# Moving a graph block's linear attention out of its per-tile steps: all tiles in the first thirteen steps, kept over the transposed input

## What was changed

The tile's query, divisor and attention output leave the steps. They become "ticks", one for each tile and one more; 8, 7, 5, 5, 4, 4, 4, 3, 2, 2, 2, 2, 2 of them stand at the end of the first thirteen steps. On PE they stand between the start of the next tile's sum and its rest, and each adds at most one group of edges. A tick's result, with the residual and the output bias in it, overwrites the tile's part of `xts`, as `base`; its share of the gate goes into `xgs`. PE adds the bias as a product with a row of ones in the bank `pD`.

The sums are copied unscaled from the bank, both halves in one operation; PE turns and joins them by two matmuls for each half of the columns, the second with an identity scaled by 1/2048. The scaling by the degree moves behind the projection. Loads of the residual follow the ticks, the first thirteen steps are written out rather than looped, the degrees are read from the copy behind the node's output, and `finite` takes the mask of the experts' output.

```diff
+TICKS_OF = (8, 7, 5, 5, 4, 4, 4, 3, 2, 2, 2, 2, 2)
+base = xts[:, :, :, :].rearrange("p t k n -> p t (k n)")
 # scalar engine
-                a.activation(ss, pA[:, 0:D], ACT.Copy, scale=rdeg[:, 0:1]).then_inc(S["ah_ok"], 1)
+                a.activation(ss, pA[:, :], ACT.Copy).then_inc(S["ah_ok"], 1)
+            def tick(i):
+                a.wait_ge(S["d_ps"], i + 1)
+                a.sem_inc(S["act_hold"], 1)
+                a.activation(dn, pT[:, 0:D], ACT.Identity, bias=eps[:, 1:2]).then_inc(S["dn_ok"], 1)
+                if not isinstance(i, int) or i + 1 < NT:
+                    query(i + 1)
 # PE
+                def attend():
+                    for m in range(DK):
+                        pe.matmul(pD[:, 0:GW], qn[:, m * P:(m + 1) * P], ms[:, m, :], start=(m == 0), stop=False)
+                    pe.matmul(pD[:, 0:D], tri[0:1, :], bob[0:1, :], start=False, stop=True).then_inc(S["o_ps"], 1)
+                def tick(i):
+                    inner = not isinstance(i, int)
+                    if inner or i < NT:
+                        pe.wait_ge(S["qf_ok"], i + 1)
+                        pe.sem_inc(S["pe_hold"], 1)
+                        divisor()
+                    if inner or i + 1 < NT:
+                        query(i + 1)
+                    if inner or i >= 2:
+                        pe.wait_ge(S["xo_ok"], i - 1)
+                        pe.sem_inc(S["pe_hold"], 1)
...
+                    if inner or i >= 1:
+                        attend()
+                    sum_some()
 # project_sum
-                    for m in range(DK):
-                        ins = pe.matmul(pX[:, 0:GW], qn[:, m * P:(m + 1) * P], ms[:, m, :], start=False, stop=(m == DK - 1))
 # turn_sums
-                        ins = pe.transpose(pT[:, k * P:(k + 1) * P], ss[:, k * P:(k + 1) * P], ident[:, :])
+                        pe.matmul(pT[:, k * P:(k + 1) * P], ss[:, k * P:(k + 1) * P], ident[:, :], start=True, stop=False)
+                        ins = pe.matmul(pT[:, k * P:(k + 1) * P], ss[:, D + k * P:D + (k + 1) * P], ident_lo[:, :], start=False, stop=True)
 # step, PE
-                    if inner or t < NT:
-                        pe.wait_ge(S["qf_ok"], t + 1)
-                        pe.sem_inc(S["pe_hold"], 1)
-                        if inner or t + 1 < NT:
-                            query(t + 1)
-                        divisor(t).then_inc(S["qd_ps"], 1)
...
                         sum_start(load_span(t + 1))
+                        if not inner and t < ATT:
+                            ticks_of(t)
                         sum_rest()
 # vector engine
+                def result(i):
...
+                    k.mark(v.tensor_tensor(xgs[:, i, :], pD[:, D:GW], xgs[:, i, :], ALU.add))
+                    v.tensor_tensor(base[:, i, :], pD[:, 0:D], xres, ALU.add).then_inc(S["xo_ok"], 1)
+                def tick(i):
+                    inner = not isinstance(i, int)
+                    if inner or i < NT:
+                        shares(i)
+                    if inner or i + 1 < NT:
+                        queries(i + 1)
+                    if inner or i >= 1:
+                        result(i - 1)
-                    v.tensor_tensor(rows_sb[:, t % RB, 0:D], pX[:, 0:D], tb, ALU.add).then_inc(S["x1_ok"], 1)
+                    v.scalar_tensor_tensor(rows_sb[:, t % RB, 0:D], pX[:, 0:D], rdeg[:, 0:1], base[:, t, :], ALU.mult, ALU.add).then_inc(S["x1_ok"], 1)
 # step, vector engine
-                        degrees(t)
                     if inner or t + 1 < NT:
                         next_tile(t)
-                    if inner or t < NT:
-                        combine(t)
                     if inner or 1 <= t <= NT:
                         node_out(t - 1)
+                    if inner or t < NT:
+                        degrees(t)
...
-                    if inner or t < NT:
-                        shares(t)
-                    if inner or t + 1 < NT:
-                        queries(t + 1)
-                    if inner or t < NT:
-                        residual(t)
                     if inner or 1 <= t <= NT:
                         route(t - 1)
                     if job:
                         post(t - T0 - 1)
+                    if not inner and t < ATT:
+                        ticks_of(t)
```

More of the change, by code:

```diff
@@ L67 @@
 JB = 4
+TICKS_OF = (8, 7, 5, 5, 4, 4, 4, 3, 2, 2, 2, 2, 2)
+TICK0 = [sum(TICKS_OF[:t]) for t in range(len(TICKS_OF) + 1)]
+ATT = len(TICKS_OF)
+assert TICK0[-1] == NT + 1 and ATT > T0 + 1
 FB = 4
@@ L349, in _, with load_res @@
             sp.dma_start(xres, x_t[0, :, :]).then_inc(S["xr_in"], 16)
-            def load_res(t, last=False):
-                sp.wait_ge(S["tb_ok"], t)
+            def load_res(i, last=False):
+                sp.wait_ge(S["xo_ok"], i)
                 hold(sp, "sp_hold")
@@ L357, in load_res, with load_res_of @@
                 else:
-                    sp.dma_start(xres, x_t[bass.ds(t, 1), :, :].rearrange("t p d -> p (t d)")).then_inc(S["xr_in"], 16)
+                    sp.dma_start(xres, x_t[bass.ds(i, 1), :, :].rearrange("t p d -> p (t d)")).then_inc(S["xr_in"], 16)
+            def load_res_of(t):
+                lo, hi = max(TICK0[t], 1), min(TICK0[t + 1], NT - 1)
+                if lo < hi:
+                    with sp.Fori(lo, hi) as i:
+                        load_res(i)
+                if TICK0[t] <= NT - 1 < TICK0[t + 1]:
+                    load_res(NT - 1, True)
             def store_x1(t, last=False):
@@ L425, in step @@
                     load_out(t)
+                if isinstance(t, int) and t < ATT:
+                    load_res_of(t)
                 if not isinstance(t, int) or 1 <= t <= NT:
                     stored(t - 1)
-            step(0, False, False, False, True)
-            with sp.Fori(1, T0 - 2) as t:
+            for t in range(T0 - 2):
                 step(t, False, False, False, True)
@@ L434, in _ @@
             step(T0, True, True, "first")
-            with sp.Fori(T0 + 1, NT - 2) as t:
+            for t in range(T0 + 1, ATT):
+                step(t)
+            with sp.Fori(ATT, NT - 2) as t:
                 step(t)
@@ L676, in ready, with query @@
             def ready(t):
-                a.wait_ge(S["rdeg_ok"], t + 1)
+                a.wait_ge(S["agg_done"], t + 1)
                 a.sem_inc(S["act_hold"], 1)
-                a.activation(ss, pA[:, 0:D], ACT.Copy, scale=rdeg[:, 0:1]).then_inc(S["ah_ok"], 1)
[L682 to L687, removed]
+                if not isinstance(t, int) or t > 0:
+                    a.wait_ge(S["rdeg_ok"], t)
                     a.sem_inc(S["act_hold"], 1)
-                    a.wait_ge(S["qd_ps"], t + 1)
+                a.activation(ss, pA[:, :], ACT.Copy).then_inc(S["ah_ok"], 1)
+            def query(i):
+                a.wait_ge(S["q_ps"], i + 1)
+                a.sem_inc(S["act_hold"], 1)
                 for out_, f in ((qr, ACT.Relu), (qe, ACT.Exp)):
@@ L693, in query, with ticks_of @@
                 ins.then_inc(S["qe_ok"], 1)
-            def divisor(t):
-                a.wait_ge(S["qd_ps"], t + 2)
-                a.activation(qn, pQ[:, D:2 * D], ACT.Identity, bias=eps[:, 1:2]).then_inc(S["dn_ok"], 1)
+            def tick(i):
+                a.wait_ge(S["d_ps"], i + 1)
+                a.sem_inc(S["act_hold"], 1)
+                a.activation(dn, pT[:, 0:D], ACT.Identity, bias=eps[:, 1:2]).then_inc(S["dn_ok"], 1)
+                if not isinstance(i, int) or i + 1 < NT:
+                    query(i + 1)
+            def ticks_of(t):
+                lo, hi = TICK0[t], min(TICK0[t + 1], NT - 1)
+                if lo < hi:
+                    with a.Fori(lo, hi) as i:
+                        tick(i)
+                if lo <= NT - 1 < TICK0[t + 1]:
+                    tick(NT - 1)
             def deviation(t):
@@ L760, in step @@
                     softmax(t - 1)
+                if not inner and t < ATT:
+                    ticks_of(t)
             query(0)
-            step(0, False, False, False)
-            with a.Fori(1, T0 - 1) as t:
+            for t in range(T0 - 1):
                 step(t, False, False, False)
@@ L767, in _ @@
             step(T0, True, True, False)
-            with a.Fori(T0 + 1, NT - 1) as t:
+            for t in range(T0 + 1, ATT):
+                step(t)
+            with a.Fori(ATT, NT - 1) as t:
                 step(t)
@@ L926, in sum_rest, with query @@
                     pe.reg_mov(at_r, last)
-                def query(t):
+                def query(i):
                     for m in range(DK):
@@ L932, in query @@
                             ins = pe.matmul(pQ[:, m * P:(m + 1) * P], wqs[:, k, m * P:(m + 1) * P],
-                                            xts[:, bass.ds(t, 1), k, :].rearrange("p t n -> p (t n)"),
+                                            xts[:, bass.ds(i, 1), k, :].rearrange("p t n -> p (t n)"),
                                             start=(k == 0), stop=(k == DK - 1))
```

(93 more changed lines are left out.)

68 lines of the change are left out of this document (30 added, 38 removed).

## The computation

```python
# x: (6250, 256) f32; src, dst: (100000,), dst sorted; dst = 6250 * u**2, so low nodes have most edges
xn = layernorm(x)
Wh = xn @ W + b
summed = segment_sum(Wh[src], dst, 6250)
deg = segment_sum(ones(100000), dst, 6250)
h_gnn = summed / maximum(deg, 1)[:, None]
q, k, v = elu(xn @ wq + bq) + 1, elu(xn @ wk + bk) + 1, xn @ wv + bv   # 8 heads of 32
kv, k_sum = einsum('lhd,lhe->hde', k, v), k.sum(0)
h_mix = (einsum('lhd,hde->lhe', q, kv) / (einsum('lhd,hd->lh', q, k_sum) + 1e-6)) @ wo + bo
x1 = x + h_gnn + h_mix
# x1 normalized, gate, softmax, argmax over 8 experts (capacity 977), then
# relu(x @ w1[e] + b1[e]) @ w2[e] + b2[e], times the probability, nan_to_num, added to x1
out = x1 + ffn(layernorm(x1))
```

## Baseline

| what | value |
|---|---|
| time, median of 3 runs | 1489.97 us (1486.41 to 1491.74) |
| the profiled execution | 1488.93 us, span 1487.2 us |
| busy PE / vector / scalar / GpSimd | 1086.4 (73%) / 817.5 (55%) / 550.0 (37%) / 916.3 us (62%) |
| 784 gathers on GpSimd | 764.1 us, 975 ns each, 313.0 us idle before them |
| 49 reciprocals of the divisors, vector | 85.9 us, 1753 ns each |
| query products on PE (pQ from xts, wqs) | 57.8 us, 392 records |
| attention products on PE (pX from shared) | 59.8 us, 196 records |
| chain that ended last | issue 27%, POOL 24%, DVE 18%, PE 13% |

### One profiled run, no edit

The page is one execution under the profiler, slowest core; times in us unless marked ns, Lnnn a source line. Parts: engine busy times, 40 slices in busy tenths (PEclk is TensorE's granted clock), DMA queues, the critical chain, the costliest instruction groups (busy, mean ns, idle before and its releaser), DMA issues.

```text
span 1487.2 us, 32776 instructions
## 1 busy us (share of the span) xinstructions
PE 1086.4 (73%) x5569; PEld 754.3 (51%) x5570; DVE 817.5 (55%) x2765; ACT 550.0 (37%) x1458; POOL 916.3 (62%) x967
## 2 busy tenths in 40 slices
PE   2669877455445547677878787888888888888896
PEld 2346544122122215445646566666666656666885
DVE  5954432232244434556657676777777677777443
ACT  2832211011021123334434444545444555455342
POOL 3546777777777776777677776667667657611111
PEclk9999996565576777899899999999999999999998
DMA  7484333443444464555455554555655545534452
GB/s 244 146 242 138 104 104 105 132 135 108 131 137 132 141 191 142 143 174 184 135 177 179 174 169 151 179 171 174 188 180 187 186 156 181 160 105 130 149 179 88
DMA packets 143360, 231.62 MB, mean 156 GB/s; under 512 B 29824, under 2 KB 87329, under 8 KB 143248
## 3 DMA queue, kind: packets, MB, share of 16 engines
q0 software_dynamic: 42896, 115.65, 26.0%
q1 hardware_dynamic: 99118, 114.27, 24.7%
q10 hardware_dynamic: 1234, 0.66, 0.2%
HBM read 197.40 MB, written 35.08 MB: 156 GB/s over the span
## 4 chain that ended last, share of the span: by engine, by line
issue 27%; POOL 24%; DVE 18%; PE 13%; DVEq 6%; DMA 4%; POOLq 3%; ACT 3%; SPq 1%; ACTq 0%; PEldq 0%
POOL shared L570 24%; PE pY L977 4%; PE pH L986 3%; DVE shared L1355 3%; PE pA L888 2%; DMA shared<-table,idx 2%; DVEq L1310 1%; DMA shared<-in_L_ffn_b_dram 1%; DVEq L1305 1%; PE pH L868 1%; DVE shared L1457 1%; DVE shared L1464 1%; DVE stats L1396 1%; DVE shared L1469 1%; DVE shared L1357 1%
## 5 line engine op out<-in xcount | busy, mean ns | idle before, releaser
L570 POOL DMA_INDIRECT shared<-table,idx x784 | 764.1, 975 | 313.0 <-issue 270.7
L888 PE MATMUL pA<-shared,onehot 128*128 x976 | 322.3, 444 | 274.0 <-POOLq L550 190.2
L888 PEld LDWEIGHTS pA<-shared,onehot 128*128 x976 | 98.5, 101 | 485.6 <-issue 415.0
L1297 DVE TENSOR_TENSOR onehot<-tile_iota,dst_t 128x512 f32 x244 | 160.1, 695 | 159.4 <-PE pA L888 125.2
L977 PE MATMUL pY<-w2s,shared 128*128 x864 | 201.6, 388 | 7.5 <-issue 4.5
L986 PEld LDWEIGHTS pH<-shared 128*128 128x128 f32 x1728 | 201.4, 192 | 2.7
L986 PE MATMUL pH<-shared 128*128 128x128 f32 x1728 | 201.7, 275 | 0.0
L977 PEld LDWEIGHTS pY<-w2s,shared 128*128 128x128 f32 x864 | 163.8, 195 | 30.0 <-issue 9.1
L680 ACT ACTIVATE shared<-pA,rdeg 128x256 f32<-128x256 f32 x49 | 23.2, 473 | 406.0 <-DVE rdeg L1367 406.0
L737 ACT ACTIVATE shared<-pH,b1s 128x128 f32<-128x128 f32 x432 | 120.4, 374 | 67.1 <-PE pH L986 55.6
L510 POOL DMA_INDIRECT out_dram<-shared,jtok x54 | 55.1, 1020 | 110.7 <-issue 110.7
(11 more groups left out here) (245 smaller groups left out, 1501.8 us busy)
## 6 DMA issues: line engine op xcount, KB each, us to landing
shared<-in_L_ffn_w_dram SPq DMA_DIRECT2D x108, 512.0 KB
shared<-table,idx POOLq DMA_INDIRECT x784
w2s<-in_L_ffn_w_dram SPq DMA_DIRECT2D x8, 1024.0 KB, 6.5
rows<-rows_sb SPq DMA_DIRECT2D x7, 1040.0 KB, 15.0
shared<-rows SPq DMA_DIRECT2D x54, 130.0 KB
shared<-in_L_ffn_b_dram SPq DMA_DIRECT2D x54, 128.0 KB
shared<-in_x_dram SPq DMA_DIRECT2D x12, 512.0 KB, 8.7
table<-w2s SPq DMA_DIRECT2D x12, 512.0 KB, 3.0
```

The lines of the kernel that those rows point to most:

```text
L570: g.indirect_dma_start(gathered[:, s * G + j, :], None, table[:, :], bass.IndirectOffsetOnAxis(ap=idx[:, q * G + j:q * G + j + 1], axis=0) ...
L888: m = pe.matmul(pA[:, :], onehot[:, n % OQ, j, :], gathered[:, (f % RQ) * G + j, :], start=False, stop=final and j == G - 1)
L1297: v.tensor_tensor(onehot[:, n % OQ, :, :], tile_iota[:, :].rearrange("p (a n) -> p a n", a=1).broadcast_to([P, G, P]), dst_t[:, bass.ds(ch ...
```

## A guess before measuring

The prediction took GpSimd's gathers to bound the kernel until roughly 700 us and the vector engine the late stage. Savings of 40 us in 27 late steps and 10 us behind the last gather gave 1440 us, range 1414 to 1466.

## On the chip

New time over old: 0.9766, so faster.

The changed kernel takes 1454.68 us (median of 4 runs, 1452.42 to 1458.72) where the kernel before takes 1490.81 us beside it: a ratio of 0.9766, 95% interval 0.9737 to 0.9796. It is 2.3% faster.

What follows compares the result with a forecast made beforehand.

Steps and rivals of the forecast that it cites:

- The length of a late step: Late stage: 16.5 us a step after the change, from 18.2 us, with GpSimd's gathers and scatters (16.1 us) as the next limit.
- The two other limits: Late steps of the changed kernel: PE needs about 14 us a step and the vector engine 14 us.
- not by 4 us: Late steps: the vector engine loses near 3.5 us of work a step, 4 us with the waits.
- Where the time is saved: Late stage: 40 us from about 820 to 1300 us, and 10 us in steps behind the last gather.
- the reading that the vector engine held the gathers back: Late stage: only 56 gathers go out in 100 us, and the chain that ends last runs through the vector engine.
- 27 steps from 820 us: Late stage from about 820 to 1300 us: 27 steps save 1.5 us each, 40 us.
- four further steps: Behind the last gather, free of GpSimd: four steps save 2.5 us each, 10 us.
- The moved work: Gather-bound stage: 49 rounds of some 5 to 6 us, about 270 us in 450 us, mostly hidden.
- The danger that was named: First thirteen steps: rounds of 9 us fill the ring, gathers stall, some 80 us lost, 1515 us; chance of slower 0.05.
- The price of the doubled transposes: PE in each step: eight records of 0.275 us replace two transposes of 0.27 us, so PE pays back 1.65 us.

## Looking back

### Why the prediction held for the time, and failed on where the gain lies

**The main cause.** The attention's work on the vector engine bound the late steps. With it gone, the steps from tile 24 to 46 fell from 18.02 to 16.54 us, 32.6 us of the 34.7 us by which the span shrank. In the kernel before the chain that ended last stays on the vector engine from 916 to 1357 us; in the changed kernel it has no piece of that engine from 958 to 1327 us. With only the 1.75 us reciprocal of each step replaced by a 0.35 us operation in the kernel before, the span fell from 1487.2 to 1461.7 us, which shows the cause directly; that chain has no piece of the vector engine left from 909 to 1334 us. With the joining of the halves put back on the vector engine and the attention left moved, the kernel took 1451.85 us against 1454.68 us for the whole change: the joining on PE has no part in the gain that the spread of these runs, 10 us, would show.

**The length of a late step came out right, partly by luck.** The prediction took 16.5 us, from 10.2 gathers and two scatters of GpSimd at 1.32 us each. Measured: 16.54 us from tile 24 to 46. But this is the mean of 17.39 us to tile 36 and 15.52 us behind it, and the chain has GpSimd only in the first part (958 to 1042 us and 1105 to 1145 us). From 1145 to 1327 us the chain is PE's alone, 15.35 us a step: with the scatter of expert rows taken off GpSimd the ten steps to tile 46 still took 15.69 us.

**The two other limits lay higher than was summed.** The prediction gave PE and the vector engine 14 us a step each. PE needs 15.35 us. The vector engine needs about 15.1 us: with the scatter off GpSimd and half of the experts' second product off PE, all but one of the ten steps to tile 46 took 15.0 to 15.7 us at the vector engine's own pace. So the change relieved it by about 2.9 us from 18.0 us, not by 4 us.

**Where the time is saved was wrong.** The prediction put 40 us ahead of the last gather and 10 us behind it. The last gather moved by 6.1 us; the last node output, 62.5 us behind it before, stands 37.1 us behind it now. The failed step is the reading that the vector engine held the gathers back. It held the sums back, while GpSimd ran ahead of them into the ring and waited for PE only 6.2 us in 330 us. With the reciprocal replaced in the kernel before, the last gather moved by 7.6 us and the distance behind it by 16.3 us. 56 gathers in 100 us went out from 1000 us on in both kernels.

The reading had a small part of the truth. The last 223 gathers took 394.9 us before and 380.7 us after the change, 14.2 us less, of which 8.0 us went to their later start. GpSimd's idle time ahead of its scatter of rows fell in that stretch from 21.7 to 12.1 us. With the reciprocal alone replaced the stretch took 393.1 us and that idle time was 20.6 us, so it was not the reciprocal that did it; what did stays open.

**Two terms were mis-sized.** The saving was counted for 27 steps from 820 us; the chain of the kernel before is on the vector engine only from 916 us, and the changed kernel makes up time only from tile 24's output at 940 us on, so it is 22 steps. And four further steps at 2.5 us were counted for 10 us; the last two outputs gained 2.7 us and the jobs behind them 3.2 us. The first is 40 - 32.6 = 7.4 us and the second 10 - 5.9 = 4.1 us of the 15.3 us between the 50 us forecast and the 34.7 us by which the span shrank.

**The moved work was nearly hidden, as forecast, but not free.** Tile 18's output came 9.4 us later than before. With the attention left out of the changed kernel altogether it came 3.1 us later, so the queries, divisors and products of all 49 tiles cost some 6.3 us in the stage that waits for gathers. It is a difference of two traced executions, and runs of the changed kernel differ by as much; the other 3.1 us stay open. At tile 24 3.8 us of the delay were left, which is the rest of the 15.3 us. The danger that was named, rounds of 9 us that fill the ring and cost 80 us, did not come: from 300 to 400 us 76 gathers went out in both kernels.

**The price of the doubled transposes was too high.** The prediction added up records, eight for two, and had PE pay 1.65 us. On the chain the four joining products take 0.88 us and two transposes 0.22 us, so it is 0.66 us. A binding PE step is 15.35 us, not 14, since 0.7 us go by between one group of edges and the next. Both errors are behind other limits: with 9 us in 200 less for PE the late steps did not shorten.

**What bounds the late step now is not one engine.** PE needs 15.35 us a step and the vector engine about 15.1 us, so relieving PE alone hands the step to the vector engine. With the scatter and half the product cut together, the last gather came 18.9 us earlier and the steps from tile 36 on still took 15.64 us (15.52 in the changed kernel). The kernel took 1423.12 us: by the spans 18.9 us came ahead of the last gather and 16.9 us in the expert jobs behind the last node output. Beside this, single steps of 20 to 25 us wait for loads of rows, biases and weights, which no late step of the kernel before did; no run took these loads away.

### What to carry to other kernels

Ask of a bound stage not only which engine is last, but also whether the producer ahead of it waits. A ring lets the producer run at its own pace while the consumer falls behind; a faster consumer then saves mainly the distance that had built up behind the producer's last item, here 62.5 us less the 37.1 us that stay. Work that depends on nothing in a stage can be moved under a stage that waits for its gathers at a small price (here some 6 us for 121 us of vector work, and PE's part beside it), and the price and the place of the gain are read by following single items, such as the last gather and the last output, rather than busy shares.

### What was unexpected of the hardware

- **GpSimd hides its own register work behind a scatter.** The removal of a 1.02 us scatter left 0.51 us more idle time around it, so only half of it was saved. Register instructions run from 1018.94 to 1019.62 us under a scatter that lasts from 1018.68 to 1019.68 us. Gathers follow each other at 0.95 + 0.30 us, with 0.30 us of idle time between them in all kernels. The Trainium skill, DMA: Bandwidth & Descriptors, section SWDGE vs HWDGE vs iDMA, says that for DMAs issued from GpSimd a core of that engine computes the descriptors in software. In line with this, the trace has each gather keep GpSimd busy for 978 ns on the mean.
- **The reciprocal costs five times an operation of the same shape.** It took 1753 ns for 128x256, the multiply-add in its place 349 ns. The Trainium skill, VectorE: DVE Perf Modes, section Walkthrough: the 8-slice pipeline in each mode, says that the reciprocal is an iterative divide with a repeat count of 8; the trace shows a longer time, by a factor of 5.0, but not what makes it.
- **PE's clock rose with the moved work.** The granted clock is 1.00 (2.4 GHz) or 0.50 (1.2 GHz) at any time. From 300 to 700 us its mean was 0.75 before, with 966 PE records, and 0.89 with 1558 records; with the attention left out it was 0.67 with 969 records. One record of the products that sum the edges took a mean of 398 ns in the whole changed kernel and 444 ns before.
